# A routed mixture of experts behind attention: scatter-adds replaced by plain scatters and two adding DMA passes

## The chip, the cores and the metric

The kernel runs on one core of one Trainium2 chip. The metric is the device time of one execution in microseconds, as the median of several runs. A program on the chip has five instruction streams: TensorE (PE; its weight loads are shown as PEld), VectorE (DVE), ScalarE (ACT), GpSimd (POOL) and SyncE (SP). SP issues the plain DMAs of this kernel and POOL the indirect ones; all of them are carried out by the core's 16 DMA engines.

## What the reference computes

The input x has 32 sequences of 256 tokens with 128 features, 8192 tokens in all. The result is, cut to what matters:

```
x = x + attention(layernorm(x), W_Q, W_K, W_V, W_O)          # 16 heads of 8, causal, with a position bias
xn = rmsnorm(layernorm(x)) * ln_w
logits = xn @ Wg + bg                                        # 8 experts
we = softmax over the two largest logits, 0 for the others
x = x + sum over experts e of we[e] * ((silu(xn @ W1a[e] + b1a[e]) * (xn @ W1b[e] + b1b[e])) @ W2[e] + b2[e])
```

The hidden width of an expert is 512. So each token's output row is a sum of three rows of 128 floats (512 B): the x that attention left, called x1 here, and the weighted rows of two experts, its first and its second choice.

## The kernel before

The kernel has two parts, one after the other.

**Part A** (up to L993) does attention, a sequence at a time in a software pipeline, and routes the tokens. For each 128-token tile VectorE finds the two experts of each token, and the row in which each of the two copies of the token is to stand, in a table `expert_inputs` in DRAM that is sorted by expert. POOL sends both copies there with plain indirect DMAs (`send_rows`, L412), 128 rows of 528 B in each: the 128 features, the number of the row to which the token's result goes, and the gate weight. SP stores each sequence's x1 to DRAM (L343), into a tensor `sums` of 8192 rows and 512 spare ones. The table `result_rows` holds for both copies the token's own number, so both experts' results are aimed at the same row of `sums`.

**Part B** (from L1000) computes the experts, in 39 slots of 512 rows. The 16384 copies would fill 32 slots; there are 7 more because the last slot of an expert may be partly empty. Empty rows are aimed at the 512 spare rows of `sums`. A slot's work goes over the engines in this order:

- SP loads the slot's 512 rows (`load`, L1082).
- PE transposes them (L1236), ACT and DVE split them in two parts for the matmuls (L1158, L1189), PE computes the hidden layer in four pieces of 2 x 3 matmuls (L1226), ACT applies the silu (L1153) and DVE multiplies the halves (L1176).
- PE multiplies the hidden values with W2, 16 tiles by 2 halves, shown as 32 matmuls (`y_psb`, L1247), DVE adds b2 (`ys`, L1207).
- POOL multiplies the 512 x 128 values with the gates (L1119) and sends the rows to DRAM in four indirect DMAs of 128 rows (L1127). They are adding ones: `compute_op=ALU.add` makes the DMA engines read the row of `sums`, add, and write it back.

Each engine's program is one loop over the slots with the same iteration order, and within an iteration the order of the instructions is written out by hand; PE's runs `hidden(0)`, transpose of the next slot, `hidden(1)`, `y_psb` of the slot before, `hidden(2)`, `hidden(3)`. Buffers are double (index s or o = 1 - s).

Two waits tie the slots to the scatters. Since two slots may add to the same row, POOL waits until the four scatters of the slot before have landed, before it issues those of the next one:

```
pool.wait_ge(y_weighted, 2 * k + s)

wait(pool, y_scattered[s], 64 * k)        # the slot before; its buffer has the other parity
pool.sem_inc(turn, 1)
for t in range(4):
    nc.gpsimd.indirect_dma_start(sums_dram, ..., ys[:, o, t, :], None, compute_op=ALU.add)
```

And DVE, before it overwrites `result_now` (the row numbers that a scatter reads, L1185), waits until the scatters of two slots before that used the same buffer have landed. In DVE's order this wait stands ahead of the split of the next slot's input (L1189) and of `hidden(1)` (L1176).

**The end.** When all scatters have landed, SP copies `sums` to the output in four DMAs of 1 MB each from DRAM to DRAM (L1106), and waits for them. Then the program ends.

Of the kernel before, what the change touches and what calls it, by code (L numbers as in the profile page):

```python
# [15 lines left out]
def build_program(nc, x_in, wq_in, wk_in, wv_in, wo_in, const_f32, const_bf16, ln_w_in, wg_in, bg_in, w1a_in, b1_in,  # L16
                  w1b_in, w2_in, b2_in, route_f32, route_bf16, empty_in, result_rows_in, out):
    fp32 = mybir.dt.float32
# [3 lines left out]
    ALU = mybir.AluOpType  # L22
# [3 lines left out]
    P = 128  # L26
    NB, S, D = x_in.shape
# [4 lines left out]
    TILES = NB * NT  # L32
    EPS = 1e-5
    RMS_EPS = 2.0 ** -23
    E, _, F = w1a_in.shape
    FC = F // P

    CHUNK = 4 * P

    SLOT_TILES = 2 * TILES * P // CHUNK + E - 1  # L40

    REGION = TILES * P // CHUNK + 1
    EMPTY_TILES = SLOT_TILES - 2 * TILES * P // CHUNK
# [6 lines left out]
    with ctx:  # L50
# [3 lines left out]
        def sem(name):  # L54
            return ctx.enter_context(nc.semaphore(name))
# [5 lines left out]
        ident = cf[:, 3:3 + P]  # L61
        mv_all = sb("mv_all", [P, TILES, 2], fp32)
        xs_dram = nc.dram_tensor("expert_inputs", [(E * REGION + EMPTY_TILES) * CHUNK, ROW], fp32, kind="Internal").ap()
        sums_dram = nc.dram_tensor("sums", [TILES * P + CHUNK, D], fp32, kind="Internal").ap()
        w1 = sb("w1", [P, E, 2, F], fp32)
        b1 = sb("b1", [P, E, 2 * FC], fp32)
        ln_w = sb("ln_w", [P, 1], fp32)
# [14 lines left out]
        def wait(eng, semaphore, value):  # L82

            if not isinstance(value, int) or value > 0:
                eng.wait_ge(semaphore, value)

        with ExitStack() as part_a:
# [201 lines left out]
            def _(sp):  # L289
# [23 lines left out]
                sp.dma_start(b1[:, :, :], b1_in).then_inc(experts_loaded, 16)  # L313

                sp.dma_start(xs_dram[E * REGION * CHUNK:, :], empty_in[E * CHUNK:, :]).then_inc(empty_filled, 16)
                sp.dma_start(sums_dram[TILES * P:, :], x_in[0:CHUNK // S].rearrange("b s d -> (b s) d")).then_inc(x1_stored, 16)
                x1_rows = sums_dram[0:TILES * P, :].rearrange("(t p) d -> p t d", p=P)

                def iteration(i, h, even):

# [679 lines left out]
        with ExitStack() as part_b:  # L1000
# [36 lines left out]
            y_done = sem("y_done")  # L1037
            y_ready = sem("y_ready")
            y_scattered = [sem(f"y_scattered{i}") for i in range(2)]
            out_stored = sem("out_stored")  # L1040

            y_weighted = sem("y_weighted")
            turn = sem("turn")
# [6 lines left out]
            def slot_schedule(eng, iteration, load=True):  # L1050

                def step(j):
                    e = experts(eng, max(j - 1, -1), 3) if load else None
                    if load and j < 0:
                        e = (None,) + e
                    iteration(j // 2, j % 2, e, nxt=j + 1 < SLOT_TILES, mid=0 <= j < SLOT_TILES, last=j >= 1)
                for j in range(-1, 2):
                    step(j)
                with eng.Fori(1, SLOT_TILES // 2, 1) as k:
                    e = experts(eng, 2 * k - 1, 4) if load else (0,) * 4  # L1060
                    for s in range(2):
                        iteration(k, s, e[s:s + 3], nxt=True, mid=True, last=True)
                for j in range(SLOT_TILES - 1, SLOT_TILES + 1):
                    step(j)
# [3 lines left out]
            @block_b.sync  # L1068
            def _(sp):
                def tiles_of(first_tile, n):  # L1070

                    return nc.values_load_multi_w_load_instructions(slot_tile[0:1, bass.ds(first_tile + 1, n)], [sp.engine],
                                                                    min_val=0, max_val=E * REGION + EMPTY_TILES - 1)[1]

                def load(k, s, tile=None):
                    j = 2 * k + s

                    wait(sp, xgT_ps, j - 1)
                    wait(sp, next_taken, j - 1)
                    tile = tiles_of(j, 1)[0] if tile is None else tile  # L1080
                    rows = xs_dram[bass.ds(tile * CHUNK, CHUNK), :].rearrange("(t p) r -> p t r", p=P)
                    sp.dma_start(xg[:, s, :, :], rows).then_inc(xg_loaded[s], 16)  # L1082
                first_tiles = tiles_of(0, 2)

                sp.wait_ge(tails_filled, 16 * E)
                sp.wait_ge(empty_filled, 16)
                sp.wait_ge(scattered, 16 * 2 * TILES)
                load(0, 0, first_tiles[0])
                load(0, 1, first_tiles[1])
                sp.dma_start(w2[:, :], w2_in).then_inc(w2_loaded, 16)  # L1090
                sp.dma_start(b2[:, :], b2_in.rearrange("(a e) d -> a (e d)", a=1)
                             .to_broadcast([P, E * D])).then_inc(w2_loaded, 16)
                with sp.Fori(1, SLOT_TILES // 2, 1) as k:
                    load(k, 0)
                    load(k, 1)
                load(SLOT_TILES // 2, 0)


                sp.wait_ge(y_scattered[0], 64 * ((SLOT_TILES + 1) // 2))
                sp.wait_ge(y_scattered[1], 64 * (SLOT_TILES // 2))  # L1100

                pieces = 4
                length = TILES * P // pieces
                out_rows = out.rearrange("b s d -> (b s) d")
                for q in range(pieces):
                    sp.dma_start(out_rows[q * length:(q + 1) * length, :].rearrange("(a r) d -> a (r d)", a=P),  # L1106
                                 sums_dram[q * length:(q + 1) * length, :].rearrange("(a r) d -> a (r d)", a=P)
                                 ).then_inc(out_stored, 16)
                sp.wait_ge(out_stored, 16 * pieces)

            @block_b.gpsimd
            def _(pool):
                def iteration(k, s, e, nxt, mid, last):
                    if last:

                        o = 1 - s
                        pool.wait_ge(y_ready, 2 * k + s)
                        pool.sem_inc(turn, 1)
                        nc.gpsimd.tensor_tensor(ys[:, o, :, :], ys[:, o, :, :],  # L1119
                                                gate_now[:, o, :].unsqueeze(2).to_broadcast([P, 4, D]),  # L1120
                                                ALU.mult).then_inc(y_weighted, 1)
                        pool.wait_ge(y_weighted, 2 * k + s)

                        wait(pool, y_scattered[s], 64 * k)
                        pool.sem_inc(turn, 1)
                        for t in range(4):
                            nc.gpsimd.indirect_dma_start(  # L1127
                                sums_dram, bass.IndirectOffsetOnAxis(result_now[:, o, t:t + 1], 0),
                                ys[:, o, t, :], None, compute_op=ALU.add).then_inc(y_scattered[o], 16)
                pool.wait_ge(x1_stored, 16 * (NB + 1))  # L1130
                slot_schedule(pool, iteration, load=False)

            @block_b.scalar
            def _(act):
# [126 lines left out]
def layout_constants():  # L1261
# [36 lines left out]
    route16 = np.concatenate([q[:, None] < q[None, :], np.ones((P, P))], 1).astype(bf16)  # L1298

    empty = np.zeros((15 * 512, P + 4), np.uint32)  # L1300
    empty[:, P] = TILES * P + np.arange(15 * 512) % 512
    result_rows = (np.arange(TILES)[None, :, None] * P + q[:, None, None] + np.zeros((1, 1, 2))).astype(np.uint32)
    return f32, b16, route, route16, empty.view(np.float32), result_rows


# [33 lines left out]
```

## Time and profile before

| | us |
|---|---|
| median of 3 runs | 1242.73 |
| lowest, highest | 1241.07, 1243.2 |
| the profiled execution's own time | 1244.95 |
| its span, first to last instruction | 1243.1 |
| PE busy | 1096.3 (88%) |
| DVE busy | 903.4 (73%) |
| POOL busy | 672.6 (54%) |
| ACT busy | 539.0 (43%) |

Times within the profile count from the first instruction. The page of the profile has the busy time of each engine, the same in 40 slices of the span (31 us each), the DMA queues, the chain of waits that ended last, and groups of instructions; its queries show instructions in order of time, the waits, and the DMA traffic of a stretch. Part A fills the span up to about 810 us, the slots of part B run from about 820 to 1228 us, and the copy to the output fills the rest.

### The profile page before, as it was taken

The numbers are of one execution on the slowest core, as the hardware profiler recorded it, in microseconds if no ns is written. First come the engines' busy times: TensorE is split into PE (matmuls) and PEld (weight loads), VectorE is DVE, ScalarE is ACT, GpSimd is POOL, SyncE is SP. The second block draws the span as 40 slices with busy tenths as digits, with TensorE's granted clock in tenths as the row PEclk, the third lists the DMA queues.
The fourth block names the chain that finished last, engine by engine and source line by source line (L and its number), as shares of the span: only waits on it lengthen the run. The fifth ranks groups of instructions, "written<-read, shape, count | busy, mean of one in ns | idle before, by whom it ended". The sixth has DMA issues, their size and how long they took to land.

```text
span 1243.1 us, 27318 instructions
## 1 busy us (share of the span) xinstructions
PE 1096.3 (88%) x7876; PEld 774.2 (62%) x7877; DVE 903.4 (73%) x2383; ACT 539.0 (43%) x1005; POOL 672.6 (54%) x763
## 2 busy tenths in 40 slices
PE   4999999999999999999999998159999999999980
PEld 2566655655555555555555555148888888888860
DVE  5788888989889888888888985436666555555540
ACT  1355544544544545445445444034444444444420
POOL 4233254454454554553553554507777777777773
PEclk9899999999999999999999998569999999999995
DMA  8300000000000000000000001153333444443335
GB/s 272 120 3 11 8 29 10 21 23 12 21 23 10 23 22 11 23 21 12 23 18 14 24 22 34 50 188 52 51 51 51 58 56 54 54 53 52 51 27 150
DMA packets 64600, 56.25 MB, mean 45 GB/s; under 512 B 7360, under 2 KB 57664, under 8 KB 64192
## 3 DMA queue, kind: packets, MB, share of 16 engines
q0 software_dynamic: 26560, 18.89, 10.9%
q1 hardware_dynamic: 38000, 36.86, 10.3%
q8 instruction: 20, 0.33, 0.1%
q14 instruction: 20, 0.16, 0.0%
HBM read 31.61 MB, written 31.58 MB: 51 GB/s over the span
## 4 chain that ended last, share of the span: by engine, by line
PE 40%; DVE 18%; issue 16%; POOL 10%; DMA 9%; ACT 3%; DVEq 1%; SPq 1%; POOLq 0%; ACTq 0%
POOL sums L1127 10%; DMA sums<-ys,result_now 8%; PE x L811 6%; DVE negmax L568 5%; DVE km L553 4%; PE ab_ps L1226 4%; PE s L823 4%; PE x L857 3%; PE s L844 2%; PE y_psb L1247 2%; PE s L824 2%; PE s L827 2%; PE x L810 2%; ACT hi L465 2%; PE x L874 1%
## 5 line engine op out<-in xcount | busy, mean ns | idle before, releaser
L1127 POOL DMA_INDIRECT sums<-ys,result_now x156 | 252.7, 1620 | 91.8 <-DMA sums<-ys,result_now 51.2
L377 POOL TENSOR_SCALAR qm<-qs 32x512 fp32r<-32x512 f32 x256 | 160.2, 626 | 238.2 <-DVE qs L545 186.0
L568 DVE TENSOR_REDUCE negmax<-s 128x2 f32<-128x512 f32 (+1 forms) x384 | 244.9, 679 | 5.7 <-issue 2.9
L1226 PE MATMUL ab_ps<-xhl,w_now 128*128 128x512 f32 x936 | 241.2, 404 | 7.7 <-DVE hT L1176 3.2
L1226 PEld LDWEIGHTS ab_ps<-xhl,w_now 128*128 128x128 f32 x936 | 169.9, 190 | 47.8 <-DVE hT L1176 11.0
L1153 ACT ACTIVATE sa<-ab_ps,bias_now 128x512 f32<-128x512 f32 x156 | 107.5, 689 | 198.5 <-PE ab_ps L1226 191.4
L1176 DVE SCALAR_TENSOR_TENSOR hT<-ab_ps,bias_now,sa 128x512 f32<-128x512 f32 x156 | 116.2, 746 | 79.2 <-ACT sa L1153 70.3
L497 ACT ACTIVATE pk<-s 128x512 f32<-128x512 f32 x256 | 139.5, 599 | 49.4 <-PE s L847 49.3
L1247 PEld LDWEIGHTS y_psb<-w,hT 128*128 128x128 f32 x1248 | 145.3, 192 | 4.6 <-issue 1.4
L1247 PE MATMUL y_psb<-w,hT 128*128 x1248 | 145.7, 275 | 1.0 <-DVE hT L1176 1.0
L412 POOL DMA_INDIRECT expert_inputs<-xrows,slot_now x112 | 109.8, 981 | 46.0 <-issue 34.3
L553 DVE CAST km<-ks 32x512 fp32r<-32x512 f32 x256 | 122.8, 480 | 5.5 <-DVE slot_now L692 2.9
L844 PE MATMUL s<-qm,ks 128*128 128x512 f32 x256 | 116.4, 505 | 0.5 <-ACT pk L477 0.3
L827 PE MATMUL s<-km,qs 128*128 128x512 f32 x256 | 109.6, 486 | 0.6 <-DVE negmax L568 0.6
L461 ACT CAST maxT<-x 16x256 fp32r<-16x256 f32 x64 | 23.2, 362 | 172.5 <-PE x L919 172.5
L545 DVE SCALAR_TENSOR_TENSOR ks<-hi,cf,x 128x512 fp32r<-128x512 f32 x64 | 47.8, 747 | 48.8 <-ACT hi L465 48.8
L857 PE MATMUL x<-pk,va 128*32 128x256 f32 x1024 | 81.8, 391 | 0.0
L823 PE MATMUL s<-km,qs 128*128 128x512 f32 x128 | 62.8, 512 | 19.6 <-DVE negmax L568 17.1
L1119 POOL TENSOR_TENSOR ys<-ys,gate_now 128x512 f32<-128x512 f32 x39 | 61.7, 1582 | 31.5 <-DVE ys L1207 31.4
L811 PE MATMUL x<-xnT,wk 128*128 128x256 f32 x256 | 76.8, 396 | 0.0
L810 PE MATMUL x<-cb 128*128 128x256 bf16 x256 | 71.3, 279 | 6.0 <-issue 3.5
L811 PE MATMUL x<-xnT,wq 128*128 128x256 f32 x256 | 74.0, 384 | 0.0
(147 smaller groups left out, 1962.4 us busy)
## 6 DMA issues: line engine op xcount, KB each, us to landing
xg<-expert_inputs SPq DMA_DIRECT2D x39, 264.0 KB, 3.2
w<-in_dram SPq DMA_DIRECT2D x3, 2048.0 KB, 14.4
qm<-maxT SPq DMA_DIRECT2D x256, 4.0 KB
sums<-xs SPq DMA_DIRECT2D x32, 128.0 KB, 1.8
sums<-ys,result_now POOLq DMA_INDIRECT x156, 3.4
expert_inputs<-in_dram SPq DMA_DIRECT2D x8, 264.0 KB, 4.5
expert_inputs<-in_dram SPq DMA_DIRECT2D x1, 1848.0 KB, 15.5
expert_inputs<-xrows,slot_now POOLq DMA_INDIRECT x112
```

The source lines that it names most:

```text
L377: last = nc.gpsimd.tensor_scalar(qm[buf][32 * head:32 * head + 32, 2 * h:2 * h + 2, head, :], qs[32 * head:32 * head + 32, 2 * h:2 * h + 2 ...
L497: nc.scalar.activation(pk0[:, u - 1, 2 * b:2 * b + 2, :].rearrange("p h q -> p (h q)"), s2[:, b, :], ACT.Exp).then_inc(exp_ready, 1)
L553: last = nc.vector.tensor_copy(km[32 * head:32 * head + 32, 2 * p:2 * p + 2, head, :], ks[32 * head:32 * head + 32, par, 2 * p:2 * p + 2, :])
L568: reduce(dst, src, AX.X, ALU.max, negate=True).then_inc(max_ready, 1)
L811: last = nc.tensor.matmul(dst, w[:, ch, :], xnT[:, par, :], start=False, stop=True)
L827: nc.tensor.matmul(s1[:, b, :], qs[:, c, P:S], km[:, c, 2 * b:2 * b + 2, :], start=True, stop=False)
L844: nc.tensor.matmul(s2[:, b, :], ks[:, par, c, 0:P], qm[par][:, c, 2 * b:2 * b + 2, :], start=True, stop=False)
L857: nc.tensor.matmul(X[0][32 * head:32 * head + 32, c * S:(c + 1) * S], va[:, par, 0, first_head + head, :], pk0[:, c, head, :], start=True, ...
L1127: nc.gpsimd.indirect_dma_start(sums_dram, bass.IndirectOffsetOnAxis(result_now[:, o, t:t + 1], 0), ys[:, o, t, :], None, compute_op=ALU.ad ...
L1176: stt(hT[:, s, c, :], ab_ps[c % 2][1][:, :], bias_now[:, s, FC + c:FC + c + 1], sa[:, c % 2, :], ALU.add, ALU.mult).then_inc(h_ready, 1)
L1226: last_i = nc.tensor.matmul(ab_ps[c % 2][ab][:, :], w1_now[:, s, wpart, ab, c * P:(c + 1) * P], xhl[:, s, xpart, :], start=m == 0, stop=m ...
L1247: last_i = nc.tensor.matmul(y_psb[o][:, t * D:(t + 1) * D], hT[:, o, c, t * P:(t + 1) * P], w2[:, bass.ds(e[0] * F + c * D, D)], start=c = ...
```

## The change

- POOL's indirect DMAs in part B are plain: they write the rows, without adding. They go to a new DRAM tensor `expert_outputs` (`ys_dram`) of 2 x 8192 rows and spare ones: first choices' results have their places in the first 8192 rows, second choices' in the next 8192, and each empty row has a spare row of its own. So no row is written twice, and POOL's wait for the slot before is gone.
- SP stores x1 straight to the output, no longer to `sums`. The tensor `sums` is gone, and with it a DMA of 256 KB at the start that filled its spare rows. POOL's wait for the stores of x1 moves from the start of part B to behind its loop.
- The copy at the end is gone. In its place POOL issues, once everything has landed, four DMAs of 1 MB that add the first choices' rows to the output, and four that add the second choices', each of these after a wait for the landing of the first pass's DMA on the same quarter. `max_dma_last_dim=8192` keeps their runs at 8 KB.

```diff
--- before.py
+++ after.py
@@ -61,7 +61,8 @@
         ident = cf[:, 3:3 + P]
         mv_all = sb("mv_all", [P, TILES, 2], fp32)
         xs_dram = nc.dram_tensor("expert_inputs", [(E * REGION + EMPTY_TILES) * CHUNK, ROW], fp32, kind="Internal").ap()
-        sums_dram = nc.dram_tensor("sums", [TILES * P + CHUNK, D], fp32, kind="Internal").ap()
+        ys_dram = nc.dram_tensor("expert_outputs", [2 * TILES * P + (EMPTY_TILES + E) * CHUNK, D], fp32, kind="Internal").ap()
+        out_rows = out.rearrange("b s d -> (b s) d")
         w1 = sb("w1", [P, E, 2, F], fp32)
         b1 = sb("b1", [P, E, 2 * FC], fp32)
         ln_w = sb("ln_w", [P, 1], fp32)
@@ -313,8 +314,7 @@
                 sp.dma_start(b1[:, :, :], b1_in).then_inc(experts_loaded, 16)
 
                 sp.dma_start(xs_dram[E * REGION * CHUNK:, :], empty_in[E * CHUNK:, :]).then_inc(empty_filled, 16)
-                sp.dma_start(sums_dram[TILES * P:, :], x_in[0:CHUNK // S].rearrange("b s d -> (b s) d")).then_inc(x1_stored, 16)
-                x1_rows = sums_dram[0:TILES * P, :].rearrange("(t p) d -> p t d", p=P)
+                x1_rows = out_rows.rearrange("(t p) d -> p t d", p=P)
 
                 def iteration(i, h, even):
 
@@ -1037,7 +1037,9 @@
             y_done = sem("y_done")
             y_ready = sem("y_ready")
             y_scattered = [sem(f"y_scattered{i}") for i in range(2)]
-            out_stored = sem("out_stored")
+            PIECES = 4
+            first_added = [sem(f"first_added{q}") for q in range(PIECES)]
+            second_added = sem("second_added")
 
             y_weighted = sem("y_weighted")
             turn = sem("turn")
@@ -1095,19 +1097,6 @@
                     load(k, 1)
                 load(SLOT_TILES // 2, 0)
 
-
-                sp.wait_ge(y_scattered[0], 64 * ((SLOT_TILES + 1) // 2))
-                sp.wait_ge(y_scattered[1], 64 * (SLOT_TILES // 2))
-
-                pieces = 4
-                length = TILES * P // pieces
-                out_rows = out.rearrange("b s d -> (b s) d")
-                for q in range(pieces):
-                    sp.dma_start(out_rows[q * length:(q + 1) * length, :].rearrange("(a r) d -> a (r d)", a=P),
-                                 sums_dram[q * length:(q + 1) * length, :].rearrange("(a r) d -> a (r d)", a=P)
-                                 ).then_inc(out_stored, 16)
-                sp.wait_ge(out_stored, 16 * pieces)
-
             @block_b.gpsimd
             def _(pool):
                 def iteration(k, s, e, nxt, mid, last):
@@ -1120,15 +1109,27 @@
                                                 gate_now[:, o, :].unsqueeze(2).to_broadcast([P, 4, D]),
                                                 ALU.mult).then_inc(y_weighted, 1)
                         pool.wait_ge(y_weighted, 2 * k + s)
-
-                        wait(pool, y_scattered[s], 64 * k)
                         pool.sem_inc(turn, 1)
                         for t in range(4):
                             nc.gpsimd.indirect_dma_start(
-                                sums_dram, bass.IndirectOffsetOnAxis(result_now[:, o, t:t + 1], 0),
-                                ys[:, o, t, :], None, compute_op=ALU.add).then_inc(y_scattered[o], 16)
-                pool.wait_ge(x1_stored, 16 * (NB + 1))
+                                ys_dram, bass.IndirectOffsetOnAxis(result_now[:, o, t:t + 1], 0),
+                                ys[:, o, t, :], None).then_inc(y_scattered[o], 16)
                 slot_schedule(pool, iteration, load=False)
+
+                pool.wait_ge(x1_stored, 16 * NB)
+                pool.wait_ge(y_scattered[0], 64 * ((SLOT_TILES + 1) // 2))
+                pool.wait_ge(y_scattered[1], 64 * (SLOT_TILES // 2))
+                length = TILES * P // PIECES
+                for choice in range(2):
+                    for q in range(PIECES):
+                        if choice:
+                            pool.wait_ge(first_added[q], 16)
+                        nc.gpsimd.dma_start(
+                            out_rows[q * length:(q + 1) * length, :].rearrange("(a r) d -> a (r d)", r=16),
+                            ys_dram[choice * TILES * P + q * length:choice * TILES * P + (q + 1) * length, :]
+                            .rearrange("(a r) d -> a (r d)", r=16), accum_op=ALU.add, max_dma_last_dim=8192
+                        ).then_inc(second_added if choice else first_added[q], 16)
+                pool.wait_ge(second_added, 16 * PIECES)
 
             @block_b.scalar
             def _(act):
@@ -1298,8 +1299,9 @@
     route16 = np.concatenate([q[:, None] < q[None, :], np.ones((P, P))], 1).astype(bf16)
 
     empty = np.zeros((15 * 512, P + 4), np.uint32)
-    empty[:, P] = TILES * P + np.arange(15 * 512) % 512
-    result_rows = (np.arange(TILES)[None, :, None] * P + q[:, None, None] + np.zeros((1, 1, 2))).astype(np.uint32)
+    empty[:, P] = 2 * TILES * P + np.arange(15 * 512)
+    result_rows = (np.arange(2)[None, None, :] * TILES * P + np.arange(TILES)[None, :, None] * P
+                   + q[:, None, None]).astype(np.uint32)
     return f32, b16, route, route16, empty.view(np.float32), result_rows
```

## Rows read from the trace of the kernel before

**Rows 1.** The page: DMA share in 40 slices, and the queues

```profile
DMA  8300000000000000000000001153333444443335
...
q0 software_dynamic: 26560, 18.89, 10.9%
q1 hardware_dynamic: 38000, 36.86, 10.3%
```

**Rows 2.** The page: the chain that ended last, shares of the span

```profile
POOL sums L1127 10%; DMA sums<-ys,result_now 8%; PE x L811 6%; DVE negmax L568 5%; DVE km L553 4%; PE ab_ps L1226 4%; PE s L823 4%; PE x L857 3%; PE s L844 2%; PE y_psb L1247 2%; PE s L824 2%; PE s L827 2%; PE x L810 2%; ACT hi L465 2%; PE x L874 1%
```

**Rows 3.** Timeline, PE: start us, us, line; two early and the last three y_psb

```profile
834.87 3.73 PE L1247 MATMUL y_psb<-w,hT 128*128 x32
...
844.40 3.74 PE L1247 MATMUL y_psb<-w,hT 128*128 x32
...
1186.74 3.73 PE L1247 MATMUL y_psb<-w,hT 128*128 x32
...
1196.23 3.73 PE L1247 MATMUL y_psb<-w,hT 128*128 x32
1199.71 3.01 PE L1226 MATMUL ab_ps<-xhl,w_now 128*128 128x512 f32 x12
1203.73 3.83 PE L1247 MATMUL y_psb<-w,hT 128*128 x32 [1.00 <-DVE hT L1176]
```

**Rows 4.** Windows: us, busy us of PE, PEld, DVE, ACT, POOL, PEclk, DMA share, GB/s

```profile
834.87:1186.74 351.87, 347.69 (x2161) 303.74 (x2160) 206.10 (x430) 156.85 (x217) 264.47 (x175) 1.00 0.40 53
844.40:901.62 57.22, 57.22 (x362) 50.84 (x360) 35.60 (x73) 26.08 (x37) 44.58 (x29) 1.00 0.41 55
```

**Rows 5.** Waits in part B: us in total, times, longest us

```profile
DVE result_now L1185 <- DMA sums<-ys,result_now: 75.6, 30, 5.2
...
POOL sums L1127 <- DMA sums<-ys,result_now: 51.2, 36, 1.6
```

**Rows 6.** Timeline, POOL: the first slot, and the last two

```profile
839.69 1.04 POOL L1119 TENSOR_TENSOR ys<-ys,gate_now 128x512 f32<-128x512 f32 x1 [31.44 <-DVE ys L1207]
841.55 1.62 POOL L1127 DMA_INDIRECT sums<-ys,result_now  x1 [0.83 <-POOL ys L1119]
843.48 1.58 POOL L1127 DMA_INDIRECT sums<-ys,result_now  x1 [0.30 <-issue]
...
1209.43 1.56 POOL L1127 DMA_INDIRECT sums<-ys,result_now  x1 [1.38 <-DMA sums<-ys,result_now]
1211.30 1.58 POOL L1127 DMA_INDIRECT sums<-ys,result_now  x1 [0.30 <-issue]
1213.19 1.57 POOL L1127 DMA_INDIRECT sums<-ys,result_now  x1 [0.30 <-issue]
1215.06 1.56 POOL L1127 DMA_INDIRECT sums<-ys,result_now  x1 [0.30 <-issue]
1216.07 1.63 POOL L1119 TENSOR_TENSOR ys<-ys,gate_now 128x512 f32<-128x512 f32 x1
1219.00 1.57 POOL L1127 DMA_INDIRECT sums<-ys,result_now  x1 [1.30 <-DMA sums<-ys,result_now]
...
1224.64 1.57 POOL L1127 DMA_INDIRECT sums<-ys,result_now  x1 [0.30 <-issue]
```

**Rows 7.** Groups of instructions of POOL, 786 to 812 us: the last plain scatters of part A

```profile
L412 POOL DMA_INDIRECT expert_inputs<-pk,last_slots x16 | 15.5, 970 | 8.0 <-issue 8.0
```

**Rows 8.** Timeline, POOL: two of these plain scatters in order

```profile
806.02 0.96 POOL L412 DMA_INDIRECT expert_inputs<-pk,last_slots  x1 [0.30 <-issue]
807.28 0.96 POOL L412 DMA_INDIRECT expert_inputs<-pk,last_slots  x1 [0.30 <-issue]
```

**Rows 9.** DMA issues, whole span: KB each, median us from issue to landing

```profile
sums<-ys,result_now POOLq DMA_INDIRECT x156, 3.4
```

**Rows 10.** The output tensor: issues on the SP queue, ns each, and us to landing

```profile
L1106 SPq DMA_DIRECT2D out_dram<-sums x4: 558/581/589, 1228.0 to 1229.8; - x4
...
DMA to landing us min/median/max: 6.2/9.6/12.9
```

**Rows 11.** Windows: the final copy (columns as rows 4)

```profile
1231.00:1241.00 10.00, 0.00 (x0) 0.00 (x0) 0.00 (x0) 0.00 (x0) 0.00 (x0) 0.50 0.93 315
```

**Rows 12.** DMA, 34 to 40 us: large packets, DRAM to DRAM for the most part

```profile
DMA packets 393, 2.51 MB, mean 418 GB/s; under 512 B 188, under 2 KB 196, under 8 KB 344
...
q1 hardware_dynamic: 392, 2.50, 100.6%
```

**Rows 13.** DMA, 1225.2 to 1225.6 us: inside the burst of one scatter-add

```profile
DMA packets 108, 0.05 MB, mean 120 GB/s; under 512 B 14, under 2 KB 108, under 8 KB 108
...
q0 software_dynamic: 108, 0.05, 100.5%
```

**Rows 14.** DMA, 300 to 400 us: the plain scatters alone are on q0

```profile
q0 software_dynamic: 512, 1.08, 3.3%
```

## The prediction

> **What bounds the kernel now.** I read the page first. The DMA share [rows 1] is low through part A, 3 to 4 tenths in the slots of part B, and high only in the last slice, where the copy to the output runs. The chain that ended last [rows 2] names POOL's scatter-adds and their landings before any matmul line, with 10% and 8% of the span. The scatters stand in 390 of 1243 us, so in part B the chain must be theirs for most of the time.
>
> Next, PE's timeline [rows 3]: the start of `y_psb` marks a slot. From the 1st to the 37th of the 39 there are 36 periods in 1186.74 - 834.87 = 351.9 us, 9.77 us each. The windows [rows 4] tell two regimes apart. From 844.40 to 901.62 us lie six periods of 9.54 us in which PE is busy all of the time at a granted clock of 1.00: this is PE's own pace. Over all 36 periods PE is busy 347.7 of 351.9 us. So part B is nearly bound by PE, and POOL is only a little slower than PE; a matter of 0.24 us a slot.
>
> The waits [rows 5] show how POOL does that: it waits 51.2 us in 36 pieces for the landing of the scatters before, and DVE waits 75.6 us in 30 pieces for scatters of the same buffer, with the work that PE needs queued behind that wait. POOL's timeline [rows 6] shows the price at the end. The last slot's four adds start at 1219.00 us, although its `y_psb` has ended at 1203.73 + 3.83 = 1207.56 us; the last add starts at 1224.64. POOL is a slot late. The copy's first issue, at 1228.0 [rows 10], marks the landing.
>
> **The change, part by part.** (1) *The loop.* Without the wait for the slot before, POOL needs in a slot one multiplication of at most 1.64 us, a gap of 0.83 until the first scatter [rows 6], and four plain scatters. A plain one of 128 rows takes 0.97 us [rows 7] and the next follows 1.27 us after its start [rows 8], against 1.57 and 1.88 for an adding one [rows 6]. That is 1.6 + 0.8 + 5.1 = 7.5 us, under PE's 9.54. DVE's wait for the scatters of two slots before then ends early. The 36 periods shrink from 351.9 to 36 x 9.54 = 343.3 us: 8.6 us saved. The bound on the other side is nothing saved, if something else holds the loop at its present pace. If the plain scatter to these places costs what an add does, the four take 7.5 us, but most of the multiplication runs beside the last scatter [rows 6], so the loop still keeps PE's pace, nearly.
>
> (2) *From the last matmul to the last landing.* The last `y_psb` starts at 1203.73 - 8.6 = 1195.1 us. In the first slot, where POOL had nothing old to do, the first scatter started 841.55 - 834.87 = 6.7 us after `y_psb` started [rows 3, 6]. So the first of the last four starts at 1201.8, the fourth 3 x 1.27 later at 1205.6, and it lands 2.7 us after that (an add needs 1228.0 - 1224.64 = 3.3 from its start, close to the median of 3.4 [rows 9], and the plain one issues in 0.6 less). All has landed at 1208.3 instead of 1228.0: 19.7 us saved, the loop's 8.6 among them. With scatters at the price of adds it would be 2.4 less; nothing in this term can be more, as PE's pace holds it.
>
> (3) *The end.* Now: the first issue at 1228.0, the last landing 12.9 us after the last issue at 1229.8 [rows 10], the end at 1243.1. Inside, the copy moves 315 GB/s [rows 11], so 4.19 MB take 13.3 us, and 15.1 - 13.3 = 1.8 us are issue, start and exit. After: the same 4.19 MB are added twice, and the second pass on a quarter waits only for the first pass on it, while three other quarters are under way, so the two passes join without a gap. POOL's issue should take about 1.6 us like its adds, not 0.58 [rows 10]; the seven later issues lie beside transfers of over 3 us each. Fixed part: 1.8 + 1.0 = 2.8 us.
>
> The transfers are the unknown: no row shows an add from DRAM to DRAM with large runs. Bounds: from below, an add costs what the copy does, 13.3 us a pass, 26.6 in all. From above, it goes at the rate of the scatter-adds: within a burst these move 120 GB/s [rows 13], 34.9 us a pass, 69.8 in all. To choose I ask what an add does more. A plain scatter's engine time is 3.3% of 16 x 100 us for 1.08 MB [rows 14], 20.5 GB/s for an engine, and the copy has 315 / 16 = 19.7: so rows of 528 B lose nothing against long runs. An add has 120 / 16 = 7.5 GB/s, 2.6 times as slow. A factor of 2 is explained if an engine must read both addends; the other 0.6 (some 16 ns for a row of 512 B) may belong to the row or to the bytes. I take it as the row's, which vanishes in runs of 8 KB, since the factor of 2 has a cause that stays: 26.6 us a pass, 53.3 in all.
>
> The Trainium skill, in Collectives: The Full Stack, section The bandwidth ceiling, says that a reducing transfer runs at half the rate of a copying one because both operands are read through the same ring, not because of the addition. By that rule the term is the 53.3 us that I took; its own estimate from absolute figures (32.35 GB/s on two engines, so 259 GB/s on 16) would make it 32.4 us. The trace has no such transfer to hold against either; the page's factor is under the 2.6 of [rows 13, 14].
>
> (4) *Without effect.* x1 goes to another tensor with the same bytes. The missing 256 KB DMA at the start is one of the last in a queue, and saves under 1 us of transfer that PE doesn't wait for. POOL's wait for x1 was long fulfilled at 841 us and is so at the end. The spare rows only grow in number.
>
> **Sum.** 1208.3 + 2.8 + 53.3 = 1264.4 us of span, against 1243.1: 19.7 saved, 41.0 lost, 21.3 slower. The profiled execution's own time, 1244.95, is above the runs' median of 1242.73; I put the change on the median, which is 0.4 under the span: **1264.0 us**.
>
> **Rivals.** *B, the adds' price belongs to the bytes*: 69.8 us for both passes, 1280.5. For it: the only adds in the trace do run at that rate. Against: their bursts are short and include their starts.
>
> *C, the engines' own limit*: two reads, but at the highest rate that an engine shows. The stretch of mostly DRAM-to-DRAM traffic at the start moves 418 GB/s [rows 12], a third more than the final copy; halved it gives 20.05 us a pass, 40.1 in all, 1250.8. For it: what slows the final copy may be shared by reads and writes, and an adding pass writes no more than a copy.
>
> *D, on the other side, the add is hidden*: the engines fetch the second addend beside the first and a pass costs what a copy pass costs, at the place where the final copy now stands. 26.6 us, 1237.3, faster by 5.4. The turning point is both passes together in 1243.1 - 1208.3 - 2.8 = 32.0 us, 16.0 each or 262 GB/s. Against: it needs more reading from an engine than [rows 12] shows, and the scatter-adds, at 2.6 times, do not hide it. *E, near the turning point*: 29.5 to 34.5 us, within 0.2% of before; the skill's absolute figure named above falls here.
>
> *F, another wait takes POOL's place in the loop* (DVE's order, say): (1) gives nothing, 8.6 us more than my forecast, 1272.6. *G, the passes use half of the engines* or are spread badly: 106.6 us, 1317.3. The old copy used them all [rows 11], share 0.93, but POOL's plain DMAs have no row here.
>
> That the change doesn't do what it says can only be F: the plain scatters are there, but PE doesn't gain.
>
> **Numbers.** 0.2% of the time, 2.5 us, is about what a measurement can tell from no change. Chances: forecast 0.38, B 0.24, C 0.16, D 0.09, E 0.04, F 0.05, G 0.04. Faster is D, 0.09; same is E, 0.04; slower the rest, 0.87. The range takes in the forecast, B, C and F, 0.83 together: from C less some 3 us for a shorter issue, 1248, to B with (2)'s 2.4 us, 1283.
>
> **What would show it.** In the profile after: `y_psb` periods of 9.54 us to the end and none of DVE's waits on scatters; plain scatters of about 0.97 us; the last landing near 1208; then a stretch of 16 busy DMA engines. Its length is the test: about 53 us at 157 GB/s of landed bytes confirms the halving, 70 is B, 40 is C, under 32 makes the forecast wrong in sign. Periods that stay at 9.77 us make (1) wrong.

## The result, and the profile after

The changed kernel takes 1254.93 us (median of four runs, 1254.86 to 1257.36), the kernel before 1242.97 us beside it (1241.07 to 1244.39). The ratio is 1.0102, with a 95% interval of 1.0084 to 1.012: slower by 12 us, clear of the 0.2% that a measurement can tell. The forecast was 1264.0 us, its range 1248 to 1283. Sign and range held; the size did not, and the time lies nearest to rival C (1250.8).

The profiled execution took 1254.87 us, with a span of 1253.0. First the page of the changed kernel, the DMA share in 40 slices, the queues, the chain that ended last, and the two kinds of DMA that POOL issues now (KB each, us to landing).

```profile
DMA  9200000000000000000000001342112112111158
...
q1 hardware_dynamic: 37840, 32.41, 9.0%
q0 software_dynamic: 10240, 27.28, 7.8%
...
DMA out_dram<-expert_outputs 2%; POOL out_dram L1127 0%; POOL expert_outputs L1114 0%
...
out_dram<-expert_outputs POOLq DMA_DIRECT2D x8, 1024.0 KB, 19.3
...
expert_outputs<-ys,result_now POOLq DMA_INDIRECT x156, 2.3
```

In the slots the DMA engines are now 1 to 2 tenths busy, where [rows 1] had 3 to 4: a plain scatter occupies them less than an adding one. The chain names the end alone, and 19.3 us to landing for a megabyte, which waits its turn behind others, is the new cost.

PE's timeline, to be held against [rows 3]: the first two `y_psb` and the last three.

```profile
832.78 3.74 PE L1248 MATMUL y_psb<-w,hT 128*128 x32
...
842.32 3.74 PE L1248 MATMUL y_psb<-w,hT 128*128 x32
```

```profile
1176.13 3.73 PE L1248 MATMUL y_psb<-w,hT 128*128 x32
...
1185.23 3.74 PE L1248 MATMUL y_psb<-w,hT 128*128 x32
1188.72 3.01 PE L1227 MATMUL ab_ps<-xhl,w_now 128*128 128x512 f32 x12
1192.73 3.83 PE L1248 MATMUL y_psb<-w,hT 128*128 x32 [1.00 <-DVE hT L1177]
```

From the 1st to the 37th slot it is 1176.13 - 832.78 = 343.35 us, 36 periods of 9.54 us; before, 351.9. The loop's term, 8.6 us, came out as forecast.

POOL's timeline, against [rows 6]: the last slot's multiplication and scatters, and the eight adding DMAs (start us, us, kernel line).

```profile
1197.60 1.03 POOL L1108 TENSOR_TENSOR ys<-ys,gate_now 128x512 f32<-128x512 f32 x1 [0.98 <-DVE ys L1208]
1199.42 0.99 POOL L1114 DMA_INDIRECT expert_outputs<-ys,result_now  x1 [0.79 <-POOL ys L1108]
...
1203.26 0.96 POOL L1114 DMA_INDIRECT expert_outputs<-ys,result_now  x1 [0.30 <-issue]
1206.11 3.53 POOL L1127 DMA_DIRECT2D out_dram<-expert_outputs  x4 [1.89 <-issue]
1214.34 0.81 POOL L1127 DMA_DIRECT2D out_dram<-expert_outputs  x1 [4.70 <-DMA out_dram<-expert_outputs]
1219.23 0.81 POOL L1127 DMA_DIRECT2D out_dram<-expert_outputs  x1 [4.09 <-DMA out_dram<-expert_outputs]
1224.13 0.81 POOL L1127 DMA_DIRECT2D out_dram<-expert_outputs  x1 [4.08 <-DMA out_dram<-expert_outputs]
1229.03 0.81 POOL L1127 DMA_DIRECT2D out_dram<-expert_outputs  x1 [4.09 <-DMA out_dram<-expert_outputs]
```

POOL waits for its work now: the last multiplication starts 1.0 us after the last `y_psb` ends. The first of the last four scatters starts 6.7 us after that `y_psb` started, as forecast. The last of the eight passes' DMAs is issued at 1229.03 us, and from there it is 24.0 us to the end of the span. Second-pass issues follow each other every 4.9 us, the time of a megabyte. Inside the passes the windows show how fast (columns as rows 4):

```profile
1215.00:1245.00 30.00, 0.00 (x0) 0.00 (x0) 0.00 (x0) 0.00 (x0) 2.58 (x4) 0.50 1.03 214
```

All engines are busy (share 1.03), at 214 GB/s of landed bytes, where the old copy had 315 [rows 11] and the forecast 157.

### The profile page after: what moved, and what is told of

Same layout as the page of the kernel before. It is cut to its first block and busy times, and to the rows that moved or that the text cites. A ratio compares the mean times of both kernels' runs of the same rounds, so it can differ in the third digit from the quotient of the medians.

```text
span 1253.0 us, 27303 instructions
## 1 busy us (share of the span) xinstructions
PE 1089.9 (87%) x7876; PEld 774.4 (62%) x7877; DVE 909.1 (73%) x2383; ACT 537.8 (43%) x1005; POOL 577.9 (46%) x771
## 5 line engine op out<-in xcount | busy, mean ns | idle before, releaser
L1227 PE MATMUL ab_ps<-xhl,w_now 128*128 128x512 f32 x936 | 236.6, 402 | 3.3 <-DVE w_now L1202 2.8
L1114 POOL DMA_INDIRECT expert_outputs<-ys,result_now x156 | 152.6, 978 | 68.4 <-issue 37.5
L1108 POOL TENSOR_TENSOR ys<-ys,gate_now 128x512 f32<-128x512 f32 x39 | 40.4, 1037 | 136.4 <-DVE ys L1208 136.4
## 6 DMA issues: line engine op xcount, KB each, us to landing
out_dram<-expert_outputs POOLq DMA_DIRECT2D x8, 1024.0 KB, 19.3
```

What stands on the lines that cost most here:

```text
L1114: nc.gpsimd.indirect_dma_start(ys_dram, bass.IndirectOffsetOnAxis(result_now[:, o, t:t + 1], 0), ys[:, o, t, :], None).then_inc(y_scattere ...
L1227: last_i = nc.tensor.matmul(ab_ps[c % 2][ab][:, :], w1_now[:, s, wpart, ab, c * P:(c + 1) * P], xhl[:, s, xpart, :], start=m == 0, stop=m ...
```

## The experiments

Eleven runs follow, of ten kernels. Spans and times of one kernel on different chips differ by a few us, and so does the start of part B: the first `y_psb` starts at 832.78 us in the changed kernel and 0.4 to 1.8 us later in the eight variants of it below. So stretches within a profile are compared, or runs beside the kernel before on the same chip.

### What an adding pass costs

**Passes that copy.** The additions are left out, so that the second choices' rows stand in the output. In this cut and the next ones of the passes, only the end of the call is shown.

```diff
-  .rearrange("(a r) d -> a (r d)", r=16), accum_op=ALU.add, max_dma_last_dim=8192
+  .rearrange("(a r) d -> a (r d)", r=16), max_dma_last_dim=8192
```

> The two final passes copy instead of adding (left out: the additions, so the output is the second choices' rows alone). Same queue, same 8 KB runs, same order. Theory R (an adding pass is slow because each DMA engine reads both addends): a pass falls from 19.7 us to between 10 us (26 GB/s read by each of 16 engines) and 13.3 us (the old final copy); both together 20 to 27 us, the run 13 to 20 us faster than the changed kernel, 1235 to 1242 us. Rival Q (POOL's queue or the 8 KB runs set the pace, not the addition): both passes stay near 39.5 us and the run near 1255. On the exit: the changed kernel ends 5.5 us after its last byte, the old one 0.8 us. If POOL's way of ending is the cause, 5.5 us stay; if it is the reading and writing back, under 2 us.

1241.92 us, span 1240.1. The windows inside the passes:

```profile
1212.00:1232.00 20.00, 0.00 (x0) 0.00 (x0) 0.00 (x0) 0.00 (x0) 2.07 (x4) 0.50 0.99 322
```

322 GB/s: POOL's queue and its 8 KB runs move data as fast as SP's old copy did. The addition costs a pass a factor of 322 / 214 = 1.5, not the 2 of the forecast. Rival Q falls. The run is 13.0 us faster than the changed kernel. The last byte moves at 1235.0 us and the program ends 5.1 us later; the end is taken up below.

**Adding passes with short runs.**

```diff
-  accum_op=ALU.add, max_dma_last_dim=8192
+  accum_op=ALU.add, max_dma_last_dim=512
```

> The adding passes with runs of 512 B instead of 8 KB, nothing else. Theory R with a price for each run (the scatter-adds' 2.6 times a plain row is 2 for the two reads and the rest for the row): the rate falls from 212 GB/s to that of the scatter-adds' bursts, 120 GB/s or a little more, 33 to 35 us a pass, the run some 26 to 31 us slower, about 1283 us. Rival (the scatter-adds are slow for another reason, such as their source in SBUF or their scattered places): the rate stays near 212 GB/s and the run near 1255.

1264.19 us, span 1262.4. The windows inside the passes, and POOL's last three issues:

```profile
1215.00:1245.00 30.00, 0.00 (x0) 0.00 (x0) 0.00 (x0) 0.00 (x0) 7.30 (x4) 0.50 1.45 182
```

```profile
1228.55 1.84 POOL L1127 DMA_DIRECT2D out_dram<-expert_outputs  x1 [3.41 <-issue]
1234.28 1.82 POOL L1127 DMA_DIRECT2D out_dram<-expert_outputs  x1 [3.90 <-issue]
1251.64 1.81 POOL L1127 DMA_DIRECT2D out_dram<-expert_outputs  x1 [15.53 <-issue]
```

Neither expectation held. The rate is 182 GB/s, between the two: a run of 512 B costs 512 x 16 / 182 = 45 ns of an engine, where at 214 GB/s its bytes alone would take 38. (The share is 1.45 because the records of neighbouring short packets, 66 ns each, overlap.) So the 120 GB/s of [rows 13] is not what adding rows of 512 B costs in a long stream. Those bursts are 128 rows long, 8 for each engine. Why they are slower, by their shortness, their source in SBUF or their scattered places, is not settled here. And POOL issued the last DMA only at 1251.64 us, 15.5 us after it was done with the one before. The engines had work from the earlier issues for most of that time; they ran at 182 GB/s until 1250.9 us and stood idle for 3.2 us, until 1254.15:

```profile
1251.00:1254.00 3.00, 0.00 (x0) 0.00 (x0) 0.00 (x0) 0.00 (x0) 1.81 (x1) 0.50 0.00 0
```

So 3.2 us of this run are a gap and not the rate. What held POOL there was not tried out.

**Passes from SBUF, adding and copying.** With 214 GB/s two causes were left. Each engine may read both addends at its own limit: 418 / 2 = 209 [rows 12]. Or the traffic at the DRAM may be the limit, since the two transfers of the copy, 2 x 322 = 644, are as much as the three of the add, 3 x 214 = 642. Both kernels take the first addend from x1 in SBUF, which leaves the experts' rows out of the output; the second also leaves the additions out.

```diff
-  ys_dram[choice * TILES * P + q * length:choice * TILES * P + (q + 1) * length, :]
-  .rearrange("(a r) d -> a (r d)", r=16), accum_op=ALU.add, max_dma_last_dim=8192
+  xs[:, 16 * q:16 * (q + 1), :].rearrange("p t d -> p (t d)"), accum_op=ALU.add, max_dma_last_dim=8192
```

> Both adding passes take their first addend from SBUF (x1, which is still there) instead of from DRAM, with the same 8 KB runs (left out: the experts' rows in the output). An adding pass moved 212 to 214 GB/s, a plain one in the same place 318 to 329. Theory R2 (each engine reads both addends, and its own reading limit of about 26 GB/s sets the pace, 418 / 2 = 209 GB/s for 16): the rate stays at 205 to 215 GB/s, the run near 1255. Rival T (the DRAM's traffic sets it: 2 x 318 = 636 GB/s for the copy and 3 x 212 = 636 for the add are the same): with one DRAM read less the rate rises toward 318 GB/s, both passes take 26 to 28 us instead of 39.5, the run near 1242.

> The same passes from SBUF, copying instead of adding (left out: every addition). One read from SBUF and one write to DRAM. R2: with adding at 205 to 215 the plain one goes at about twice that, 390 to 420 GB/s, both passes 20 to 21 us, the run about 1235. T: DRAM traffic of one write only, so also the engines' limit, about 400; the pair of this run and the one before then has a ratio well under 2.

Adding took 1256.37 us, copying 1235.63. The windows, of the adding kernel and of the copying one:

```profile
1215.00:1245.00 30.00, 0.00 (x0) 0.00 (x0) 0.00 (x0) 0.00 (x0) 3.45 (x4) 0.50 1.03 213
```

```profile
1211.00:1221.00 10.00, 0.00 (x0) 0.00 (x0) 0.00 (x0) 0.00 (x0) 2.12 (x4) 0.50 1.01 413
```

With one DRAM read less the adding pass stays at 213 GB/s, while a plain one from the same place runs at 413. The ratio is 1.94. Rival T falls. But both kernels still meet at the output, and an add that reads it and writes it back moves 2 x 213 = 426 GB/s there, about as much as the plain pass. The single packets in the traces speak against a limit at that place. An adding packet of 8 KB takes 0.63 us from either source, within 10 ns for 95 of 100, also as the engines run out of work at the end. A plain one takes 0.31 us at the least, also from either source; from DRAM many take longer, up to 0.8 us and in places more. A time for a packet that stays the same whatever the source and the load fits a pace of each engine, and not a limit that they share. So what limits an adding pass lies in the engines, at half of their best pace of 26 GB/s each. Two reads at that rate explain it. An addition that takes as long of itself would look the same; no run separates the two, and no row shows the second read by itself.

The two plain copies from DRAM to DRAM, SP's old one and POOL's, run below that limit, at 315 to 322 GB/s. That they go from DRAM to DRAM is not the whole reason. The kernel before has another such copy, the empty rows into `expert_inputs` at the start, alone on the queue from 36 to 38 us. It is held here against the final copy (1229 to 1243 us): packets and bytes, then bytes and busy share of the queue.

```profile
DMA packets 16, 0.95 MB, mean 473 GB/s; under 512 B 0, under 2 KB 0, under 8 KB 0
q1 hardware_dynamic: 16, 0.95, 109.3%
...
DMA packets 128, 4.19 MB, mean 300 GB/s; under 512 B 64, under 2 KB 64, under 8 KB 64
q1 hardware_dynamic: 128, 4.19, 87.1%
```

By busy time an engine moved 0.95 MB / (16 x 2 us x 1.093) = 27 GB/s in the first and 4.19 MB / (16 x 14 us x 0.871) = 21.5 in the second. Why the copies to the output are slower is open.

### What the loop gained

**The wait put back**, in front of the plain scatters.

```diff
   pool.wait_ge(y_weighted, 2 * k + s)
+  wait(pool, y_scattered[s], 64 * k)
   pool.sem_inc(turn, 1)
```

> The changed kernel with POOL's wait for the scatters of the slot before put back in front of the plain scatters. Theory P (the pace of a slot on POOL is four issues, a landing and the restart: 4 x 1.27 + 1.1 + 0.8 = 7.0 us with plain ones, under PE's 9.54): no change, within 1 us of the changed kernel, periods of 9.54 us, so the cheaper scatter alone had sufficed. Rival W (the wait itself is what cost): periods back toward 9.77 us and up to 20 us slower.

**Adds without the wait**, into places of their own. The tensor they add to is filled by three more stores of x1 for each sequence, so the output holds x1 too often. Not shown in the cut: POOL waits for these stores ahead of its slots.

```diff
+  for part in range(3):
+      sp.dma_start(<rows of this sequence in part of ys_dram>, xs[...]).then_inc(x1_stored, 16)
...
-  ys[:, o, t, :], None).then_inc(y_scattered[o], 16)
+  ys[:, o, t, :], None, compute_op=ALU.add).then_inc(y_scattered[o], 16)
```

> The other corner: adding scatters again (1.57 us, 1.88 from start to start), but into places of their own, without the wait; the tensor they add to is filled beforehand by three more 128 KB stores of SP for each sequence in attention (so the output holds x more often than it should, which is all that is wrong in it). Theory P: 4 x 1.88 + 1.0 + 0.8 = 9.3 us a slot or less, still under 9.54, so the periods stay at 9.54 us, and the last landing comes some 3 us later after the last y_psb than with plain ones (12.9 us from its start to the first issue of the passes now 13.4, then about 16.5). Rival: DMA or POOL can't keep up with the adds and the periods are over 9.6 us. The passes at the end stay as in the changed kernel; the stores in attention may cost up to a few us.

The first ran at 1255.4 us (ratio to the kernel before 1.010, 1.0083 to 1.0117), the second at 1261.2. Their PE timelines, the last `y_psb` of each:

```profile
1194.53 3.83 PE L1249 MATMUL y_psb<-w,hT 128*128 x32 [1.00 <-DVE hT L1178]
```

```profile
1194.05 3.83 PE L1252 MATMUL y_psb<-w,hT 128*128 x32 [1.00 <-DVE hT L1181]
```

And the first issue of the end in each:

```profile
1207.91 3.53 POOL L1128 DMA_DIRECT2D out_dram<-expert_outputs  x4 [1.88 <-issue]
```

```profile
1212.49 3.49 POOL L1131 DMA_DIRECT2D out_dram<-expert_outputs  x4 [1.98 <-DMA expert_outputs<-ys,result_now]
```

Together with the first `y_psb` of each profile and the first issue of the end (SP's or POOL's), the four corners are, in us:

| scatters | wait for the slot before | first to last `y_psb` | last `y_psb` to the end's first issue |
|---|---|---|---|
| adding (before) | yes | 1203.73 - 834.87 = 368.9 | 1228.0 - 1203.73 = 24.3 |
| adding | no | 1194.05 - 834.14 = 359.9 | 1212.49 - 1194.05 = 18.4 |
| plain | yes | 1194.53 - 834.61 = 359.9 | 1207.91 - 1194.53 = 13.4 |
| plain (changed) | no | 1192.73 - 832.78 = 360.0 | 1206.11 - 1192.73 = 13.4 |

Either edit alone takes the loop to PE's pace, since POOL's chain was only 0.24 us a slot too long; the second then adds nothing there. Theory P holds and W falls. In the drain after the last matmul the cheaper scatter is worth all of the 10.9 us, and dropping the wait alone 5.9. Here the expectation for the adds without the wait was missed: 18.4 us against about 16.5. The first of their last four scatters starts at 1203.33 us, 9.3 us after `y_psb` and not 6.7, since POOL is still busy with the slot before. The other 1.4 us by which that run is slower than the changed kernel, in spans of 1259.4 and 1253.0, lie ahead of part B (834.14 against 832.78).

### How the program ends

**The DMA at the start put back** (256 KB, onto spare rows).

```diff
+  sp.dma_start(ys_dram[(2 * TILES * P):(2 * TILES * P) + CHUNK, :],
+               x_in[0:CHUNK // S].rearrange("b s d -> (b s) d")).then_inc(x1_stored, 16)
```

> The changed kernel with the 256 KB DMA at the start put back (it now fills 512 spare rows). The changed kernel's first attention steps came 1.3 us earlier than before's, but other kernels without this DMA had them 0.0 to 1.3 us earlier. Theory N (that is scatter between executions): no change, within 1 us of 1254.9. Rival S (the DMA delays the first small transfers of attention, so its absence saved time): 1 to 1.5 us slower than the changed kernel.

1256.56 us (1253.9 to 1258.19), ratio 1.0076 (1.0057 to 1.0094), on a chip where the kernel before took 1246.59. The edit's own effect, 1 us or none, can't be told from this. The kernel with the wait kept, which lacks this DMA, starts its first `y_psb` at 834.61 us, as late as this one, 834.5. So the DMA isn't needed to explain a late start; the two theories stay unseparated.

**SP waits for the last DMAs** instead of POOL.

```diff
-  pool.wait_ge(second_added, 16 * PIECES)
...
   load(SLOT_TILES // 2, 0)
+  sp.wait_ge(second_added, 16 * PIECES)
```

> The changed kernel, but SP, not POOL, waits for the last adding DMAs; POOL is done once it has issued them. The changed kernel ends 5.5 us after its last byte, with plain passes from POOL's queue it was 5.8, the kernel before ended 0.8 us after. Theory X (POOL needs some microseconds to leave after its own wait, which here lie open at the end): the end comes 3 to 5 us earlier, about 1250 to 1252 us. Rival Y (the landing of a POOL DMA is signalled late, or the program's end waits for POOL's queue whoever waits): no change, within 1 us.

1254.15 us (1253.71 to 1254.62), ratio 1.006 (1.0043 to 1.0077). This interval overlaps the 1.0057 to 1.0094 of the run above, on the same chip, so the times alone don't settle it; the profiles do. Its last issue:

```profile
1230.38 0.81 POOL L1128 DMA_DIRECT2D out_dram<-expert_outputs  x1 [4.07 <-DMA out_dram<-expert_outputs]
```

Its span is 1252.1 us, so the end comes 21.7 us after this issue. With POOL waiting it came 24.0 us after it in the changed kernel, the one with the wait kept and the one with the DMA put back (1253.0 - 1229.03, 1254.9 - 1230.87, 1254.9 - 1230.91). So 2.3 us of the end come from where the wait stands, less than the 3 to 5 expected but over the rival's 1.

The end can be taken apart further at the last byte. No byte moves in these stretches before the end of the span, in the kernel before, in the changed one and in the one with passes that copy:

```profile
1242.40:1243.10 0.70, 0.00 (x0) 0.00 (x0) 0.00 (x0) 0.00 (x0) 0.00 (x0) 0.50 0.00 0
```

```profile
1248.10:1253.00 4.90, 0.00 (x0) 0.00 (x0) 0.00 (x0) 0.00 (x0) 0.00 (x0) 0.50 0.00 0
```

```profile
1235.10:1240.10 5.00, 0.00 (x0) 0.00 (x0) 0.00 (x0) 0.00 (x0) 0.00 (x0) 0.50 0.00 0
```

By the packets' ends it is 0.7 us from the last byte to the end in the kernel before, 5.0 in the changed one (from 1248.0), 5.1 with passes that copy, and 2.8 with SP waiting. So the addition has no part in it. The signal is not late either: the semaphore stands at 1248.33 us, 0.3 us after the last byte. Then the trace holds one instruction of POOL, a DRAIN, from 1248.51 us, 4.31 us long. With SP waiting it begins behind the last issue and ends 2.2 us after the last signal. In the kernel before it ended 1.9 us after the last scatter's landing, hidden under SP's copy. With the runs of 512 B it took 0.39 us, although POOL waits there too, and the program ended 1.1 us after the last byte. So POOL's wait is not the whole cause, and why the DRAIN was short there is open.

### A version that beats both

**Adds straight to the output.** Back to the kernel before, with x1 and the scatter-adds going to the output. The copy is gone, and there is no second table. The empty rows add zeros to rows 0 to 511, which is safe only as long as no expert's last slot holds tokens of these rows.

```diff
-  sums_dram = nc.dram_tensor("sums", [TILES * P + CHUNK, D], fp32, kind="Internal").ap()
+  sums_dram = out.rearrange("b s d -> (b s) d")
...
-  for q in range(pieces):
-      sp.dma_start(out_rows[...], sums_dram[...]).then_inc(out_stored, 16)
...
-  empty[:, P] = TILES * P + np.arange(15 * 512) % 512
+  empty[:, P] = np.arange(15 * 512) % 512
```

> The kernel before, with x1 stored to the output and the scatter-adds going straight to the output; no final copy. The empty rows, whose gate is 0, add zeros to rows 0 to 511, where no other scatter is in flight as long as no expert's last slot holds tokens of these rows. Keeps the adds at 1.57 us and the wait, so periods of 9.77 us and the last landing at about 1228. The end then comes 3 us (POOL's wait, as in the changed kernel) to 0.8 us later instead of 15.1: 1229 to 1231 us, 12 to 14 faster than before and 24 to 26 faster than the changed kernel. If the copy had been hidden or if adds to the output tensor are slower, it would be less than 8 faster than before.

> The same with SP instead of POOL waiting for the last scatters. Theory X (POOL's leaving lies open): 2 to 4 us faster than the same kernel with POOL waiting. Rival Y: equal within 1 us.

> The direct kernel with SP waiting once more, unchanged, on the chip of the run beside it: 13 to 15 us faster than the kernel before, as in its first run.

With POOL waiting 1233.97 us (ratio to the kernel before 0.9895, 0.9879 to 0.9912), with SP waiting 1231.54 (0.9881, 0.9865 to 0.9898), and that kernel again 1232.11 (0.989, 0.9874 to 0.9907), beside 1246.59 and 1246.58 for the kernel before. The last scatter with SP waiting:

```profile
1222.26 1.57 POOL L1115 DMA_INDIRECT out_dram<-ys,result_now  x1 [0.30 <-issue]
```

```profile
core 0: 1227.7 us, clock 0.968
```

The program ends 5.4 us after the last scatter's issue, 7.3 with POOL waiting (1231.9 - 1224.56), and 18.5 in the kernel before (1243.1 - 1224.64, [rows 6]). That is 13 to 15 us faster than before. The slots keep the old pace; whether less work of POOL between a landing and the next scatter would shorten them was not measured. By the two ratios, 1.0102 and 0.989, the direct kernel is some 26 us faster than the change, which had built two passes for what the scatter-adds did on the way.

## Why the prediction was right or wrong

**The loop, right.** 36 periods of 9.54 us, 8.6 us saved. The prediction also said that without the wait even adds would nearly keep PE's pace, and they do. What it did not see is that the cheaper scatter alone suffices too: the four corners show that either edit takes the whole gain.

**The drain, right.** The forecast had the first of the last scatters 6.7 us after `y_psb` and the last landing 6.5 us later. Measured are 1199.42 - 1192.73 = 6.7, and 1206.11 - 1199.42 = 6.7 to the next issue. In absolute time it came 2.2 us earlier than the 1208.3, since this execution reached part B 2.1 us earlier (832.78 against 834.87).

**The passes, mis-sized.** This is the step that missed. The factor of 2 held, and two reads remain its likely reason, but the factor was put on the wrong rate. The final copy's 315 GB/s [rows 11] was halved to 157. The copy was not at the engines' limit; the passes ran at 214 GB/s, half of the 418 of [rows 12], which was rival C's mechanism and its rate. The Trainium skill's rule (Collectives: The Full Stack, section The bandwidth ceiling: reducing runs at half the copying rate, because of two reads) agrees with the two passes from SBUF, 213 against 413, where the copy is held by the engines too, and not with those from DRAM, 214 against 322. The 259 GB/s that the prediction estimated from the same page were not reached. The transfers took 8.39 MB / 214 GB/s = 39.2 us, not 53.3: 14.1 us too much in the forecast.

**The fixed part, too small.** From the first issue to the end it was 1253.0 - 1206.11 = 46.9 us, so 46.9 - 39.2 = 7.7 us beside the transfers, where the sum had 2.8. Of the 4.9 missing, 4.3 lie after the last byte, 5.0 us against 0.7: POOL's DRAIN, which the old copy had hidden, and of which 2.3 us go when SP waits. The rest lies at the front and the edges: 1.7 us from the first issue to the first byte (1206.11 to 1207.79), and 40.2 us from the first byte to the last, 1.0 over the 39.2. The issue of a piece took 0.8 to 1.8 us, about as assumed.

**The sum.** 1264.4 - 2.2 - 14.1 + 4.9 = 1253.0 us, the span, 11.4 us under the forecast. The median is 1.9 us above this span, where I had put it 0.4 below, so that the median was missed by 11.4 - 2.3 = 9.1 us. That it was not more is in part luck: the end that the sum lacked made up for a third of what the passes had too much.

**The rivals.** B, the bytes of an add at 120 GB/s, is refuted: even runs of 512 B go at 182. D, the hidden add, is refuted by the copying passes, 26 us against 39 for both passes at their rates. C was taken as the less likely because I compared plain scatters with the copy, 20.5 with 19.7 GB/s an engine [rows 11, 14], and took the common figure for what an engine can read; [rows 12] had 26 in plain sight. E needed 29.5 to 34.5 us for both passes. F and G did not occur.

## What to carry to other kernels

Before halving a rate for an adding DMA, ask what holds the plain one: the limit to halve is the highest rate at which the engines were seen to move data, and a copy held by something else loses less than half. When a loop is a few tenths of a microsecond above another engine's pace, the first of several remedies takes the whole gain, so a remedy that brings a cost at the end must be held against the cheapest one. And a copy at the end of a kernel is first a question of whether its source could have been the output all along.

## What the runs showed of the hardware

- Adding DMAs with 8 KB runs moved 213 GB/s from SBUF and 214 from DRAM over 16 engines, against 413 and 322 for plain ones. The limit lies in the engines and not in the DRAM; that it is two reads is the likely reading, not shown by itself.
- Copies from DRAM to DRAM are not all alike: an engine moved 27 GB/s in the one at the start and 21.5 in the one to the output.
- An adding stream from DRAM to DRAM loses 15% with short runs: 182 GB/s with 512 B, 214 with 8 KB. The bursts of 128 rows from SBUF to scattered places had 120.
- An adding scatter takes POOL 1.57 us and lands 3.4 us after its start, a plain one 0.97 and 2.3.
- A program whose last wait stands on POOL, for POOL's own DMAs, ended 2.3 us later than with the wait on SP with the adding passes, and 1.9 us later with the direct scatters. It ended 5.0 us after the last byte, with 4.3 of them in POOL's DRAIN; in the run with 512 B runs the DRAIN took 0.39 us.
